# A state-space layer with routed experts on one core: first preparations during the routing, first loads ahead of the map's end, replicated loads as one DMA

## What was changed

The four DMAs of each replicated load (one for each of R = 4 states or copies) become one DMA that reads with a repeated axis. For that the partitions are ordered (channel, state) in place of (state, channel), and the layouts of log_a and rsum follow. The first two preparations are made in the routing, and each round of the map's loop makes preparation q + 2; the two after the loop are gone. The main loop's first loads are issued after the stores of the first 8 preparations and no longer wait for the map. Zeroing the second half of h goes from VectorE to GpSimd, the first scatter (of zeros) goes ahead of the map's loop on GpSimd, and one copy of gidx goes to ScalarE. In the main loop, the load of w1, at the last step for an expert, goes ahead of the loads of dt groups 1 and 2.

```diff
             def load_bc(dst, sem_in, row, jj):
                 first = jj // (2 * NG) % 4 * 2 * N + row + jj % NG * R
-                for r in range(R):
-                    src = bc_d[bass.ds(first + r, 1), :].rearrange("a t -> (a t)").partition_broadcast(RD)
-                    sp.dma_start(dst[r * RD:(r + 1) * RD, :], src).then_inc(sem_in, 16)
+                src = bc_d[bass.ds(first, R), :].unsqueeze(0).to_broadcast([RD, R, S])
+                sp.dma_start(dst, src).then_inc(sem_in, 16)
...
             def load_group(dst, src_d, sem_in, par, gh, gp):
                 src = src_d[(par * NQ + gh * GPP + gp) * RD:(par * NQ + gh * GPP + gp + 1) * RD, :]
-                for r in range(R):
-                    sp.dma_start(dst[r * RD:(r + 1) * RD, gp, :], src).then_inc(sem_in, 16)
+                sp.dma_start(dst[:, gp, :], src.unsqueeze(1).to_broadcast([RD, R, S])).then_inc(sem_in, 16)
...
                 store_dtx(q, 0, q)
+            sp.wait_ge(b_st, 16 * NG + 1)
+            sp.wait_ge(dt_st, 16 * NG + 1)
+            sp.wait_ge(dtx_st, 16 * NG + 1)
+            for gp in range(GPP):
+                load_dt(0, 0, gp)
+                load_dtx(0, 0, gp)
+                if gp == 0:
+                    load_b(0, 0)
+                    load_c(1, 1)
+            load_b(1, 1)
+            load_c(0, 0)
             sp.wait_ge(bcv_done, NG + 1)
...
-            sp.wait_ge(map_ready, 1)
-            for gp in range(GPP):
-                load_dt(0, 0, gp)
-                load_dtx(0, 0, gp)
...
                     next_b(1)
-                    if last:
-                        next_dt(1)
-                        next_dt(2)
                     if s == SPE - 1:
                         sp.wait_ge(fill_done, st * FS + FD)
                         settle(sp)
                         sp.wait_ge(w1_in, 16 * (e + 1))
                         settle(sp)
                         load_w1((e + 1) % E)
+                    if last:
+                        next_dt(1)
+                        next_dt(2)
                     next_c(0)
...
-            for k in range(2):
-                count(k)
-                if k == 0:
-                    pe.wait_ge(gate_out, 1)
-            pe.wait_ge(map_cleared, 1)
+            count(0)
             pe.wait_ge(weights_in, 16 * 7)
             pe.wait_ge(xnt_in, 32)
+            prep(0, 0, 0)
+            pe.wait_ge(gate_out, 1)
+            count(1)
+            prep(1, 0, 1)
+            pe.wait_ge(map_cleared, 1)
             with pe.Fori(0, NG) as q:
-                prep(q, 0, q)
+                prep(q + 2, (q + 2) // NG, (q + 2) % NG)
...
-            for p in (NG, NG + 1):
-                prep(p, 1, p - NG)
             pe.wait_ge(map_ready, 1)
...
+            for p in range(2):                      # ScalarE
                 evac_prep(p)
                 act.wait_ge(v_done, p + 1)
                 softplus(p)
                 log_part(p)
+            act.wait_ge(gates_ready, 1)
+            act.dma_start(xn_d[:, D:D + 2].rearrange("(i p) d -> p i d", p=P), gates[:]).then_inc(gates_out, 16)
...
-            for k in range(2):
-                act.wait_ge(dt_in[k], 16 * R)
-                decay(k, k)
+            act.wait_ge(dt_in[0], 16)
+            decay(0, 0)
+            act.wait_ge(map_ready, 1)
+            act.wait_ge(dt_in[1], 16)
+            decay(1, 1)
+            act.wait_ge(xg_in, 16 * SJ)
+            act.activation(gidx[:], slot_tok[:, 2 * SJ:3 * SJ], ACT.Copy).then_inc(gidx_done, 1)
...
+            pool.memset(h[:, GPP:2 * GPP, :], 0.0).then_inc(h_zeroed, 1)
...
-            with pool.Fori(0, NG) as q:
-                dtx_part(q, 0, q)
-            dtx_part(NG, 1, 0)
+            for p in range(2):
+                dtx_part(p, 0, p)
+            pool.wait_ge(base_out, 16 * NBASE)
+            pool.wait_ge(setup_dve, 1)
+            pool.tensor_copy(sidx[:], slot_dst[:, 0:SJ]).then_inc(sidx_done, 1)
+            pool.wait_ge(sidx_done, 1)
+            pool.wait_ge(zeroed, 2)
+            for j in range(SJ):
+                rows = bass.IndirectOffsetOnAxis(ap=sidx[:, j:j + 1], axis=0)
+                pool.indirect_dma_start(outf, rows, o_sb[:, 1, j, :], None, bounds_check=T - 1, oob_is_err=False,
+                                        compute_op=ALU.add).then_inc(o_scattered, 16)
+            with pool.Fori(0, NG - 1) as q:
+                dtx_part(q + 2, (q + 2) // NG, (q + 2) % NG)
...
                 dve.sem_inc(gate_out, 1)
+                if k == 1:
+                    prep_dt(0)
...
             dve.sem_inc(oh_used, 2)
+            prep_dt(1)
...
-                prep_dt(q)
-            prep_dt(NG)
-            prep_dt(NG + 1)
+                prep_dt(q + 2)
...
-            dve.memset(h[:, GPP:2 * GPP, :], 0.0).then_inc(scan_done, SCAN0)
+            dve.wait_ge(h_zeroed, 1)
+            dve.sem_inc(scan_done, SCAN0)
...
-    log_a = g["L0_attn_log_A"].reshape(D // (P // r), P // r, N // r, r).transpose(3, 1, 2, 0)
+    log_a = g["L0_attn_log_A"].reshape(D // (P // r), P // r, N // r, r).transpose(1, 3, 2, 0)
...
-        "rsum_d": np.tile(np.eye(P // r, dtype=np.float32), (r, 1)),
+        "rsum_d": np.repeat(np.eye(P // r, dtype=np.float32), r, axis=0),
```

More of the change, by code:

```diff
@@ L194, in ssm_moe @@
         zeroed = sem("zeroed")
+        h_zeroed = sem("h_zeroed")
         pe_route = sem("pe_route")
@@ L481, in _ @@
             for i in range(2):
-                sp.wait_ge(b_in[i], 16 * R * (STEPS + 1))
-                sp.wait_ge(c_in[i], 16 * R * (STEPS + 1))
+                sp.wait_ge(b_in[i], 16 * (STEPS + 1))
+                sp.wait_ge(c_in[i], 16 * (STEPS + 1))
             for gp in range(GPP):
-                sp.wait_ge(dt_in[gp], 16 * R * (2 * B + 1))
-                sp.wait_ge(dtx_in[gp], 16 * R * (2 * B + 1))
+                sp.wait_ge(dt_in[gp], 16 * (2 * B + 1))
+                sp.wait_ge(dtx_in[gp], 16 * (2 * B + 1))
             sp.wait_ge(b_st, 16 * (NG + 2 + STEPS) + 1)
@@ L555, in prep @@
                 pe.wait_ge(dt_done, p + 1)
+                settle(pe)
                 prep_z(par, q)
@@ L745, in _ @@
             act.wait_ge(setup_act, 3)
-            act.wait_ge(gates_ready, 1)
-            act.dma_start(xn_d[:, D:D + 2].rearrange("(i p) d -> p i d", p=P), gates[:]).then_inc(gates_out, 16)
             def evac_z(p):
@@ L796, in _ @@
                 log_part(p)
+            act.wait_ge(gates_ready, 1)
+            act.dma_start(xn_d[:, D:D + 2].rearrange("(i p) d -> p i d", p=P), gates[:]).then_inc(gates_out, 16)
+            with act.Fori(0, NG) as q:
+                p = q + 2
+                for o in range(OHQ):
+                    low_part(q * OHQ + o, o % 2)
+                    if o == 0:
+                        act.wait_ge(prep_filled, p + 1)
+                        evac_z(p).then_inc(v_done, 1)
+                    if o == 1:
+                        evac_bc(p).then_inc(bcv_done, 1)
+                        act.wait_ge(v_done, p + 1)
+                        softplus(p)
+                    if o == 2:
+                        act.wait_ge(bcv_done, p + 1)
+                        log_part(p)
             def decay(k, col):
@@ L817, in _ @@
             act.wait_ge(zeroed, 2)
-            for k in range(2):
-                act.wait_ge(dt_in[k], 16 * R)
-                decay(k, k)
+            act.wait_ge(dt_in[0], 16)
[5 more added lines that the diff above has]
+            act.activation(gidx[:], slot_tok[:, 2 * SJ:3 * SJ], ACT.Copy).then_inc(gidx_done, 1)
             slots_in(1)
-            act.wait_ge(c_in[1], 16 * R)
+            act.wait_ge(c_in[1], 16)
             act.activation(c_ps, c_sb[:, 1, 0:HALF], ACT.Copy).then_inc(c_ready, 1)
@@ L862, in c_copy @@
                         if i == 0:
-                            act.wait_ge(c_in[1], 16 * R * (st + 2))
+                            act.wait_ge(c_in[1], 16 * (st + 2))
                             act.wait_ge(dt_done, p + 2)
@@ L866, in c_copy @@
                             if i == 2:
-                                act.wait_ge(c_in[0], 16 * R * (st + 1))
+                                act.wait_ge(c_in[0], 16 * (st + 1))
                             act.wait_ge(hc_done, 4 * st + i + 1)
@@ L903, in _ @@
                         if tng == 0 and tk < GPP:
-                            act.wait_ge(dt_in[tk], 16 * R * (2 * b + ts // HPB + 1))
+                            act.wait_ge(dt_in[tk], 16 * (2 * b + ts // HPB + 1))
                         act.wait_ge(scan_done, st * NG + k + 1 + SCAN0)
@@ L1002, in _ @@
                                         bounds_check=T - 1, oob_is_err=False).then_inc(xg_in, 16)
[L1003 to L1013, removed]
             with pool.Fori(0, B) as b:
@@ L1023, in _ @@
                         if gp == 0:
-                            pool.wait_ge(b_in[j], 16 * R * (st + 1))
+                            pool.wait_ge(b_in[j], 16 * (st + 1))
                         if ng == 0 and k < GPP:
```

(2 more changed lines are left out.)

## The program it belongs to

```python
xn = layernorm(x)
# state-space part, by sequence
dt = softplus(xn @ dt_w.T + dt_b); A = -exp(log_A)      # A: channels x states
b = xn @ B_w.T + B_b; c = xn @ C_w.T + C_b
h[t] = exp(A * dt[t]) * h[t-1] + (dt[t] * xn[t]) * b[t] # channels x states
y[t] = sum over states of h[t] * c[t] + D_skip * xn[t]
# expert part
scores = softmax(xn @ wg); gates, idx = top_k(scores, 2); gates /= sum(gates)
loc = place of each choice in its expert's queue (running count); valid = loc < cap
out_e = relu(rows_of_e @ w1[e] + b1[e]) @ w2[e] + b2[e]
out = x + y + sum over the two choices of gate * valid * out_e[row]
```

## Baseline

| | before |
|---|---|
| time, median of 3 | 3977.1 us |
| profiled execution, its own time | 3972.99 us |
| its span | 3971.3 us |
| VectorE (DVE) busy | 3654.0 us (92%) |
| TensorE (PE) busy | 3274.3 us (82%) |
| GpSimd (POOL) busy | 3266.8 us (82%) |
| ScalarE (ACT) busy | 2562.4 us (65%) |
| scans: 1024 of them, mean | 2277 ns |
| weighings: 514, mean | 2266 ns |
| u products on GpSimd: 1024, mean | 2491 ns |
| loads of b, c (DMAs) | 1032 each, 128 KB each |
| loads of dt, dtx (DMAs) | 528 each, 128 KB each |

### One profiled run, no edit

How to read it: one execution, slowest core, us unless ns; L and a number is a source line. 1 busy time by engine, 2 the same in 40 slices (tenths; PEclk the granted TensorE clock), 3 DMA queues, 4 the chain that set the end, 5 groups by cost and what they waited for, 6 DMA issues and landing times.

```text
span 3971.3 us, 70138 instructions
## 1 busy us (share of the span) xinstructions
PE 3274.3 (82%) x16548; PEld 2120.0 (53%) x16548; DVE 3654.0 (92%) x2281; ACT 2562.4 (65%) x4811; POOL 3266.8 (82%) x1722
## 2 busy tenths in 40 slices
PE   7676888788888888888888888888888888878886
PEld 4354555555555555555555555555555555555554
DVE  6787999999999999999999999999998999989997
ACT  3255666667666666666666666767666667666665
POOL 0027988898888889988998899889998989888896
PEclk9898999999999999999999999999999999999998
DMA  9966666665667566565767666566766655576666
GB/s 324 343 89 153 158 157 153 166 157 136 148 153 183 151 152 157 146 157 141 164 155 175 155 153 155 135 161 157 163 158 169 154 151 142 143 171 152 158 158 155
DMA packets 382793, 646.12 MB, mean 163 GB/s; under 512 B 86845, under 2 KB 258881, under 8 KB 382081
## 3 DMA queue, kind: packets, MB, share of 16 engines
q1 hardware_dynamic: 289458, 538.92, 49.5%
q0 software_dynamic: 67776, 85.24, 14.0%
q10 hardware_dynamic: 25104, 16.91, 1.8%
HBM read 515.55 MB, written 142.80 MB: 166 GB/s over the span
## 4 chain that ended last, share of the span: by engine, by line
issue 29%; POOL 24%; PE 11%; SPq 10%; DVE 10%; DMA 8%; ACT 7%; POOLq 1%; DVEq 1%; ACTq 0%
POOL u L1028 15%; SPq L340 6%; PE bank L641 6%; POOL out_rows L987 5%; DVE h L1227 4%; DVE hc L1216 4%; DMA dt<-dt_rows 3%; SPq L328 3%; POOL xg L975 3%; ACT bank L800 2%; DMA w_sb<-w 2%; DMA dt<-x 1%; ACT ht L842 1%; PE bank L496 1%; PE bank L650 1%
## 5 line engine op out<-in xcount | busy, mean ns | idle before, releaser
L1028 POOL TENSOR_TENSOR u<-dtx,b_sb 128x1024 f32<-128x1024 f32 x1024 | 2490.3, 2491 | 229.0 <-DVE h L1227 204.4
L1227 DVE TENSOR_TENSOR_SCAN h<-bank,u 128x1024 f32<-128x1024 f32 x1024 | 2302.3, 2277 | 49.1 <-ACT bank L800 34.9
L800 ACT ACTIVATE bank<-dt,a_neg 128x1024 f32<-128x1024 f32 x1026 | 1129.0, 1108 | 553.6 <-DVE h L1227 263.2
L641 PE MATMUL bank<-xgt,w_sb 128*128 128x256 f32 x4096 | 1088.8, 412 | 335.7 <-ACT ht L842 159.2
L1216 DVE TENSOR_TENSOR hc<-h,bank 128x2048 f32<-128x2048 f32 x514 | 1164.9, 2266 | 166.7 <-ACT bank L870 165.9
L641 PEld LDWEIGHTS bank<-xgt,w_sb 128*128 128x128 f32 x4096 | 782.4, 201 | 731.9 <-issue 635.9
L650 PE MATMUL bank<-w_sb,ht 128*128 128x256 f32 x4096 | 939.0, 382 | 58.8 <-ACT o_sb L857 42.5
L650 PEld LDWEIGHTS bank<-w_sb,ht 128*128 128x128 f32 x4096 | 762.9, 191 | 253.8 <-issue 158.5
L842 ACT ACTIVATE ht<-bank,b_sb 128x256 f32<-128x256 f32 x1024 | 423.3, 463 | 314.4 <-PE bank L641 279.5
L600 PE MATMUL bank<-hc,rsum 128*32 128x512 f32 x4112 | 551.6, 609 | 3.8 <-DVE hc L1216 3.8
L987 POOL DMA_INDIRECT out_rows<-o_sb,sidx x258 | 415.4, 1610 | 126.4 <-issue 65.5
(11 more groups left out here) (114 smaller groups left out, 1813.1 us busy)
## 6 DMA issues: line engine op xcount, KB each, us to landing
b_sb<-bc_rows SPq DMA_DIRECT2D x1032, 128.0 KB
c_sb<-bc_rows SPq DMA_DIRECT2D x1032, 128.0 KB
dt<-dt_rows SPq DMA_DIRECT2D x528, 128.0 KB
dtx<-dtx_rows SPq DMA_DIRECT2D x528, 128.0 KB, 2.9
w_sb<-w SPq DMA_DIRECT2D x18, 1024.0 KB
dt_rows<-dt_n SPq DMA_DIRECT2D x137, 128.0 KB, 2.4
dtx_rows<-dtx_n SPq DMA_DIRECT2D x137, 128.0 KB
out_rows<-y_sb POOLq DMA_DIRECT2D x34, 512.0 KB
```

The source lines that it names most:

```text
L641: mm = pe.matmul(m_ps[:, c, :], w1_sb[:, kk, ch * P:(ch + 1) * P], xgt[:, kk, :], start=(kk == 0), stop=(kk == KD - 1))
L800: act.activation(a_ps[k % 2], dt[:, k % GPP, :], ACT.Exp, scale=a_neg[:, col:col + 1]).then_inc(a_ready, 1)
L1028: pool.tensor_tensor(u[:, k % UB, :], dtx[:, gp, :], b_sb[:, j, :], ALU.mult).then_inc(u_ready, 1)
L1227: dve.tensor_tensor_scan(h[:, k, :], a_ps[k % 2], u[:, k % UB, :], 0.0, ALU.mult, ALU.add).then_inc(scan_done, 1)
```

## Forecast, written ahead of the run

Bound: VectorE's chain of scans and weighings, idle 196 us waiting for ScalarE. 3977 - 150 (loop) - 22 (start) = 3805 us, set at 3795 us because quiet half sequences already run without waits; range 3755 to 3855 us.

## On the chip

Change in run time: -3.6%.

| | before | after |
|---|---|---|
| time, median | 3977.1 us | 3834.4 us (3828.9 to 3836.9) |
| ratio, 95% interval | 1 | 0.964 (0.9627 to 0.9653) |
| span of the profiled execution | 3971.3 us | 3835.2 us |
| VectorE waits for ScalarE in the main loop | 200.8 us | 73.3 us |
| first scan of the main loop | 320.77 us | 329.84 us |

The kernel is 3.6% faster. The difference of the spans, 136.1 us, is the sum of two parts of opposite sign: the main loop with its tail is 145.1 us shorter (3650.5 - 3505.4), and it begins 9.1 us later.

What follows compares the result with a forecast made beforehand.

Steps and rivals of the forecast that it cites:

- the loop's gain: Main loop, where half sequences begin: of VectorE's 196 us waiting for ScalarE, about 45 us stay and 150 us are gained.
- the start: From the map's end to the first scan: moved preparations, earlier loads and zeroing h elsewhere gain net about 22 us.
- about 5 us sooner: Where a half sequence begins: cheaper issues let dt of group 1 go out sooner, more than VectorE's 3.35 us wait.
- 0.9 us: Issue of dt loads for groups 1 and 2, taking 3.60 us, with one DMA for four at the same price each.
- 28 us: Last two preparations, about 10 us after the map's groups, plus 17 us to the first scan; could shrink to about 6.
- 5 to 10 us for the early preparation: Before the map: VectorE stands still while the second early preparation waits for the first one's store behind the bulk copy.
- The further 10 us: Main loop: quiet half sequences already run without any wait, so the forecast goes from 3805 to 3795 us.
- The strongest way to the other side: Replicated DMA lands slower: 4 us more on each of 32 half sequences, about 4090 us; slower by over 0.2%: 0.05.
- the denser burst: Main loop loads: the same bytes come closer together, one reason to keep about 45 us of the 196 us of waits.

## Looking back

### Why the prediction was right in its direction and in the size of the loop's gain, and wrong at the start

1. The main cause of the measured 143 us is that a replicated load is one DMA in place of four. Made alone, with start, routing and the order of the weight load as before, it gave 3818.4 us, ratio 0.9619; the whole change has 0.964. The prediction had placed the gain there and sized it at 150 us; from the first scan to the end the trace shows 145.1 us. VectorE's waits for ScalarE fell from 200.8 to 73.3 us. Over nine tenths of them, before and after, stand within the first five scans of a half sequence (4 of the 128 steps), where dt has just been reloaded into its single buffer. The agreement is closer than the working behind it: the prediction wanted all of its 150 us out of these waits, and they gave 127.5 us. The rest is VectorE's other idle and busy time and a shorter tail.

2. The prediction gave one reason, that SyncE writes four DMAs where one would do, and that dt so goes out too late; it expected dt of group 1 (the second of four groups of 32 channels) about 5 us sooner. Over the 31 boundaries between half sequences, that load's first issue came 8.1 us after ScalarE's last use of the tile before the change and 2.9 us after it since, 5.2 us sooner, and ScalarE's waits for dt fell from 253.8 to 34.6 us. (One DMA did not cost what one of the four had cost, as assumed: the pair of groups 1 and 2 took 1.26 us to issue, not 0.9 us.) With single DMAs and SyncE's time per load put back to 1.80 us (1.86 us before the change), the kernel has ratio 0.9771 with the idle time behind each load and 0.9773 with it ahead: 36 and 40% of the gain are lost, 27 to 50% by the intervals. That this time does act is also shown by the amounts: 1.80 us per load gives 0.977, and 4.27 us gives 1.1727, with the same DMAs.

3. The other 60% is not shown to be one thing. Part of it is issue time that the idle loop did not put back: with the loop ahead of each DMA, dt of group 1 went out as late as before (8.3 us against 8.1), but the four DMAs had then taken 1.3 us longer to issue, and in the whole loop SyncE had spent a mean of 1.95 us on a load, up to 3.68 us, where the padded load has a constant 1.8 us. Another part is that four DMAs land later, by 0.6 us behind their last issue (5.0 us against 4.4). How the gain splits between the two stays open. The queue's packets for the same 539 MB take 1966 us of each DMA engine before and 1684 us after, and the median 4 KB packet fell from 218 to 159 ns. A likely mechanism is the ports. The Trainium skill, in "SBUF — State Buffer", the part on the DMA port swizzle, maps 32 neighbouring partitions to 8 of 16 ports, and "DMA: Bandwidth & Descriptors", The descriptor swizzle, gives each engine one port in a transfer of 128 partitions. The trace agrees so far: four DMAs that write every fourth partition need 1762 us of engine time in place of 1966 us. But that kernel took 4060.2 us: its issue time rose as well, to 2.55 us for a load, and its dt of group 1 went out 11.7 us after the last use. What quicker packets are worth in kernel time stays open.

4. The start was the step that failed. The prediction took 28 us between the map's last group and the first scan, wanted them shrunk to about 6, charged 5 to 10 us for the early preparation, and booked a net gain of 22 us. The first scan came 9.1 us later. The 28 us became 21 us, and the map's last group itself ended some 15 us later than before. Two waits ate what was moved, both for the store that frees the one buffer of b and c. The first is 20.01 us: the second early preparation stands behind the bulk copy of x to out, and the issue of that store takes 36.20 us. It ends at 212.90 us, where in the kernel before it ended at 212.93 us, so making the preparation sooner gained nothing there. With the copy cut to a sixteenth the wait is 0.26 us and the first scan is 22.6 us sooner. I had seen this wait and sized it at a half to a quarter. The second I had not seen: 8.50 us at the last preparation, because the twelve first loads, 6 MB, were moved ahead of a store on which the map's last round depends. With these loads behind the store this wait is gone, the way from the last preparation but one to the first scan is 11.4 us shorter, and the kernel has ratio 0.9615. Of the 28 us, 10 are then left.

5. The range, 3755 to 3855 us, held the time of 3834.4 us. Most of the distance of 39 us from 3795 us is the start: 22 us booked as gained and 9 us lost make 31 us. The loop's 145 us in place of 150 add 5. The further 10 us taken off because quiet half sequences already run without waits had no ground: before the change every half sequence but the first had 2.8 us or more of these waits. Some 7 us go the other way, because the two profiled executions lie 136.1 us apart and the medians 142.7 us.

6. The strongest way to the other side was a replicated DMA that lands later. (Its 4 us on each of 32 half sequences make 128 us, so 4105 us, or 4083 us with the start's 22 off, and not 4090.) The kernel did not become slower, but the landing was not quick either. A dt load lands a median 7.5 us after its issue in the changed kernel, where before it was 6.9 us from the first of the four issues to the waiting decay. With the same DMAs spaced out by idle time, 1.8 us apart, it is 4.8 to 5.0 us. So the denser burst that the prediction charged for is real, and the earlier issue outweighs it.

7. The waits that are left are not the fault of the w1 load that goes ahead of dt. With the old order ScalarE's waits for dt fall from 34.6 to 9.3 us, but the ratio is 0.9632 against 0.964. Nor is dt's reload alone the cause: it happens at every half sequence, but about 68 of the 73 us stand in the 16 half sequences that begin a sequence, and 14 of the other 16 have none and took 106.3 us each. Where a sequence begins, ScalarE's decay often starts 2.4 to 5.7 us late, 37.6 us in 13 waits, with no releaser that the profile shows. What holds it there stays open.

### What to carry to other kernels

Where tiles of one buffer are reloaded at a boundary, add up the issue times ahead of the load that is needed first: here 1.2 us less per load, over the dozen loads that stand at each boundary, together with whatever else the single DMA saves, was worth 3.6%. Write a replicated load as one DMA over all 128 partitions with a repeated axis, and check afterwards what the issue of one costs and how many small packets there are.

Before moving work ahead of a bulk transfer or a burst of loads, look for a small store that frees a buffer and will now stand behind it on the same queue: here it cost 20 us in one place and 8.5 us in another, and the first scan came 9.1 us later for a move that was to bring it forward.

### What the runs showed of the hardware that I had not expected

- Issuing from SyncE is priced by shape: four DMAs of 32 neighbouring partitions took 1.86 us, four with partitions 4 apart 2.55 us, four with a repeated source over 8 rows 2.86 us, and one DMA of 128 partitions with a repeated source, four times the bytes, 0.65 us.
- With a bulk copy of 16 DMAs (1 MB each) and two weight loads ahead of it, the issue of a 32 KB store took 36.20 us; with 1 of the 16 it took 0.56 us. So much queued work holds up the issuing engine itself; at what amount that begins, no run shows.
- The time against SyncE's cost per load is far from a straight line: in the changed kernel 0.65 us gives ratio 0.964, 1.80 us 0.977, 4.27 us 1.1727. The first 1.15 us cost 0.013, the next 2.47 us cost 0.196, fifteen times as much for about twice the time. Dt of group 1 then went out 25 us after the last use of its tile, against 7 us at 1.80 us per load. Where between them the line bends, no run shows.
- The same 512 KB load lands the later the closer it follows the others: dt's median from issue to landing was 7.5 us with the loads' issues 0.65 us apart (at the loop's start), 5.0 us with 1.80 us and 3.7 us with 4.27 us.
- A DMA whose repeated source had 8 rows on its slowest dimension ran on 8 engines, by the count of its small packets, and the kernel was 7.7% slower than with the old loads, though its packets took the least engine time of the four-DMA forms (38.6% of 4294 us, 1657 us).
